# A decoder layer's ternary network: int8-valued rows and activations transposed by DMA in place of TensorE

**Profiler page.** The page is one execution under the profiler, slowest core; times in us unless marked ns, Lnnn a source line. Parts: engine busy times, 40 slices in busy tenths (PEclk is TensorE's granted clock), DMA queues, the critical chain, the costliest instruction groups (busy, mean ns, idle before and its releaser), DMA issues.

```text
span 3445.6 us, 89665 instructions
## 1 busy us (share of the span) xinstructions
PE 3182.5 (92%) x36060; PEld 2469.9 (72%) x36060; DVE 2642.6 (77%) x4830; ACT 1999.3 (58%) x4522; POOL 1233.6 (36%) x1128
## 2 busy tenths in 40 slices
PE   7998999998999879999999999999989999999996
PEld 4887888887889647777777777777756566565662
DVE  5776788888889658888888888888856666666666
ACT  2655566566777536766777676667754434344351
POOL 0444421146665543433433433443122122131312
PEclk9999999999999889999999999999999999999997
DMA  3566554446554545555455445544340000000000
GB/s 98 180 182 209 180 166 157 128 131 192 171 160 134 158 112 124 125 127 131 119 135 129 118 124 127 135 116 107 105 172 25 25 32 19 32 25 25 31 13 19
DMA packets 371721, 387.42 MB, mean 112 GB/s; under 512 B 196999, under 2 KB 279051, under 8 KB 370158
## 3 DMA queue, kind: packets, MB, share of 16 engines
q1 hardware_dynamic: 371054, 381.43, 39.4%
q10 hardware_dynamic: 256, 0.26, 0.0%
HBM read 239.72 MB, written 109.52 MB: 101 GB/s over the span
## 4 chain that ended last, share of the span: by engine, by line
PE 64%; DMA 10%; DVE 9%; SPq 7%; ACT 4%; issue 3%; POOL 2%; ACTq 0%; POOLq 0%; DVEq 0%
PE at_ps L746 23%; PE at_ps L1388 8%; PE at_ps L1368 7%; PE at_ps L890 5%; PE at_ps L870 5%; PE at_ps L833 4%; DMA self_spill<-at_proj 3%; PE at_ps L1426 2%; PE at_ps L1415 2%; DVE at_mx_cross L953 2%; DMA causal_spill<-at_proj 2%; DMA at_w_first<-cross_spill 2%; PE at_ps L775 2%; SPq L702 2%; PE at_ps L845 2%
## 5 line engine op out<-in xcount | busy, mean ns | idle before, releaser
L960 DVE TENSOR_TENSOR at_p<-at_ps,at_p 125x448 f16<-125x448 f32 (+1 forms) x1280 | 781.0, 616 | 183.1 <-ACT at_ps L913 173.6
L912 ACT ACTIVATE at_p<-at_ps 125x448 f16<-125x448 f32 (+1 forms) x1280 | 697.6, 545 | 379.6 <-PE at_ps L870 360.3
L913 ACT ACTIVATE at_ps<-at_ps 125x448 f32<-125x448 f32 (+1 forms) x1280 | 700.3, 547 | 0.0
L953 DVE TENSOR_REDUCE at_mx_cross<-at_ps 128x1 f32<-128x750 f32 x512 | 475.9, 930 | 60.7 <-PE at_ps L833 59.5
L1033 POOL TENSOR_TENSOR at_o_sum<-at_o_raw 128x256 f32<-128x256 f32 x192 | 121.3, 632 | 913.8 <-ACT at_o_raw L919 913.7
L870 PE MATMUL at_ps<-at_stacks 97*112 97x224 f16 (+2 forms) x1792 | 339.0, 258 | 21.6 <-DMA at_stacks<-at_mrow 20.0
L890 PE MATMUL at_ps<-at_values,at_p 112*128 112x33 f16 (+3 forms) x7168 | 315.8, 185 | 13.6 <-ACT at_o_raw L919 7.5
L905 ACT ACTIVATE at_proj<-at_ps 128x448 f16<-128x448 f32 (+2 forms) x320 | 154.6, 483 | 268.3 <-PE at_ps L746 268.2
L956 DVE TENSOR_REDUCE at_mx<-at_ps 128x2 f32<-128x448 f32 x512 | 304.0, 610 | 6.7 <-PE at_ps L845 5.3
L890 PEld LDWEIGHTS at_ps<-at_values,at_p 112*128 112x128 f16 (+1 forms) x7168 | 284.5, 97 | 33.8 <-ACT at_o_raw L919 10.2
L1368 PE MATMUL at_ps<-at_xt,at_early 128*128 128x256 f16 x1792 | 301.5, 275 | 5.5 <-ACT at_w_first L1450 4.4
(11 more groups left out here) (210 smaller groups left out, 6911.4 us busy)
## 6 DMA issues: line engine op xcount, KB each, us to landing
at_x_res<-x SPq DMA_DIRECT2D x124, 256.0 KB, 2.9
cross_spill<-at_proj SPq DMA_DIRECT2D x64, 487.0 KB, 2.9
at_x_rows<-x SPq DMA_DIRECT2D x92, 256.0 KB, 4.4
at_prep<-bit SPq DMA_DIRECT2D x32, 512.0 KB, 4.6
at_early<-ctx SPq DMA_DIRECT2D x32, 512.0 KB, 4.2
at_stacks<-cross_spill SPq DMA_DIRECT2D x64, 243.5 KB, 3.6
causal_spill<-at_proj SPq DMA_DIRECT2D x64, 224.0 KB, 2.0
at_stacks<-causal_spill SPq DMA_DIRECT2D x128, 112.0 KB, 2.2
```

The costliest lines, as they stand in the source:

```text
L912: act.activation(mem.p_hi[0:self.KC, n % 4, :], scores, ACT.Exp, scale=EXP_SCALE)
L913: act.activation(scores, scores, ACT.Exp, scale=EXP_SCALE).then_inc(self.exp_done, 1)
L953: dve.tensor_reduce(self.mx[:, at, t, h:h + 1], mem.ps_qk[:, :, 0:self.KT // 2], AX.XY, ALU.max).then_inc(self.max_done, 1)
L960: dve.tensor_tensor(mem.p_lo[0:self.KC, n % 4, :], mem.ps_st[0:self.KC, self.st_bank(b, g, n), 0:2 * T], mem.p_hi[0:self.KC, n % 4, :], AL ...
```

**Timings so far.**

| | before |
|---|---|
| time, median of 3 | 3447.51 us (3444.95 to 3449.84) |
| the profiled execution | 3447.34 us, its span 3445.6 us |
| TensorE busy | 3182.5 us (92%), weight loads 2469.9 us |
| VectorE, ScalarE, GpSimd busy | 2642.6, 1999.3, 1233.6 us |
| granted TensorE clock, mean | 0.973 of full |
| DMA in the last ten of 40 slices | 0 tenths busy, at most 32 GB/s |
| TensorE transposes of these rows (L1407) | 560, median 219 ns each |
| VectorE copies behind them (L1554) | 75, 128x1024 f16 in about 0.68 us |

**Computes.**

```python
def act_quant(x):
    scale = 127.0 / jnp.clip(jnp.max(jnp.abs(x), axis=-1, keepdims=True), 1e-05)
    return jnp.clip(jnp.round(x * scale), -128.0, 127.0) / scale
def bitlinear(x, w, b):                    # rmsnorm, 8-bit rows, ternary weights
    return jnp.einsum('bsd,fd->bsf', act_quant(rmsnorm(x)), weight_quant(w)) + b
...
x = layernorm(x + causal_self_attention(x))        # x: 16 x 224 x 512, LoRA projections
h = self_attention(x); y = ln1(x + h)
h = cross_attention(y, ctx); y = ln2(y + h)        # ctx: 16 x 750 x 512
h = relu(y @ fc1_w + fc1_b) @ fc2_w + fc2_b        # 512 -> 2048 -> 512
y = ln3(y + h)
x = layernorm(x + y)
h = gelu(bitlinear(x, w1, b1), approximate=False)  # 512 -> 2048
x = layernorm(x + bitlinear(h, w2, b2))            # 2048 -> 512
```

**Patch.** Jobs "xq" and "h" are gone from TensorE and VectorE. SyncE issues a transposing DMA from SBUF to SBUF in their place, one per tile: 128x512 f16 (128 KB) for x, 128x2048 f16 (512 KB) for the activations. The product of batch b - 2 moves into step b, behind f0. The transposes of the next batch's x (fx0, fx1, still on TensorE, f32) move ahead of c1, the second layer's last tile. In `end` the same replacement is made.

```diff
@@ class FeedForward, __init__ @@
-        self.G_JOBS = ["xq"] + [f"g{n}" for n in range(2 * self.FB)] + [f"h{n}" for n in range(self.FC // 4)]
+        self.G_JOBS = [f"g{n}" for n in range(2 * self.FB)]
+        self.xqt_in, self.hqt_in = ([sem(f"{name}{t}") for t in range(2)] for name in ("xqt_in", "hqt_in"))
@@ step @@
         for n in range(self.FC // 2):
-            if late and n == self.FC // 2 - 1:
-                yield of("xq", b - 1)
             for part in range(4):
                 yield of(f"f{n}", b, (0, 1), part)
-
-            chain = ("norm5", "apply5", "x5", "x_scale", "x_round") if b > 1 else (
-                "apply3", "norm5", "apply5", "x5", "x_scale", "x_round")
-            if late and n < len(chain):
+            if later and n == 0:
+                yield of("norm5", b - 1)
+                yield from self.product(b - 2)
+
+            chain = (None, "apply5", "x5", "x_scale", "x_round", "xq in") if b > 1 else (
+                "apply3", "norm5", "apply5", "x5", "x_scale", "x_round", "xq in")
+            if late and n < len(chain) and chain[n] is not None:
                 yield of(chain[n], b - 1)
...
+        yield of("fx0", b + 1)
+        yield of("fx1", b + 1)
         if late:
             yield of("h_scale", b - 1)
             yield of("h_round", b - 1)
+            yield of("hq in", b - 1)
         yield of("z", b, (0,))
-        if b == 0:
-            yield of("fx0", b + 1)
-            yield of("fx1", b + 1)
         yield of("c1", b, (1,))
         yield of("z", b, (1,))
-        if late:
-            for n in range(self.FC // 4):
-                yield of(f"h{n}", b - 1)
         yield of("norm3", b)
         if b > 0:
-            yield of("fx0", b + 1)
-            yield of("fx1", b + 1)
-        if b > 0:
             yield of("apply3", b)
-        if late:
-            for t in range(2):
-                yield of(f"d{t}", b - 1, (t,))
-                yield of("z2", b - 1, (t,))
-            yield of("bias2", b - 1)
+
+    def product(self, b):
+
+        for t in range(2):
+            yield self, f"d{t}", b, (t,), 0
+            yield self, "z2", b, (t,), 0
+        yield self, "bias2", b, (0, 1), 0
@@ end @@
-        yield from (old(f"h{n}", 0, 1) for n in range(self.FC // 4))
-        yield from (of("xq", 0), of("z", 1), of("norm3", 1), old("d0", 0), of("apply3", 1), of("norm5", 1), of("apply5", 1),
-                    old("z2", 0), of("x5", 1), old("d1", 1), of("x_scale", 1), of("x_round", 1), old("z2", 1),
-                    old("bias2", 0, 1))
...
+                    old("hq in", 0, 1))
+        yield from (of(kind, 0) for kind in ("norm5", "apply5", "x5", "x_scale", "x_round", "xq in"))
+        yield from (of("z", 1), of("norm3", 1), old("d0", 0), of("apply3", 1), of("norm5", 1), of("apply5", 1),
+                    old("z2", 0), of("x5", 1), old("d1", 1), of("x_scale", 1), of("x_round", 1), of("xq in", 1),
+                    old("z2", 1), old("bias2", 0, 1))
...
-        yield from (of("d0", 0), of("h_scale", 1), of("h_round", 1))
+        yield from (of("d0", 0), of("h_scale", 1), of("h_round", 1), of("hq in", 1))
@@ sync @@
+        elif kind == "xq in":
+            for t in tiles:
+                sp.wait_ge(self.x_dve, self.done("x_dve", "x_round", b, t))
+                if b > 0:
+                    sp.wait_ge(self.g_full, self.g_index[f"g{self.FB * t + self.FB - 1}", b - 1, t] + 1)
+                sp.dma_start(self.xqt[:, :, t * P:(t + 1) * P], self.xq[:, t, :], transpose=True).then_inc(self.xqt_in[t], 16)
+        elif kind == "hq in":
+            for t in tiles:
+                sp.wait_ge(self.h_dve, self.done("h_dve", "h_round", b, t))
+                wait(sp, self.d_full, 2 * (b - 1) + t + 1 if b > 0 else 0)
+                sp.dma_start(self.hqt[:, :, t * P:(t + 1) * P], self.hq[t], transpose=True).then_inc(self.hqt_in[t], 16)
@@ tensor @@
-            if kind == "xq" or kind[0] == "h":
...
-                    for c in range(4):
-                        last = pe.transpose(out[:, c * ROWS + t * P:c * ROWS + (t + 1) * P],
-                                            src[:, (c0 + c) * P:(c0 + c + 1) * P], mem.ident16[:, :])
...
+            pe.wait_ge(self.xqt_in[t], 16 * (b + 1))
...
-            pe.wait_ge(self.g_free, self.g_index[f"h{FC // 4 - 1}", b, t] + 1)
+            pe.wait_ge(self.hqt_in[t], 16 * (b + 1))
@@ vector @@
+            if b < self.last:
+                wait(dve, self.z2_done, 2 * b)
...
-        elif kind == "xq" or kind in self.G_JOBS and kind[0] == "h":
...
-            dve.tensor_copy(dst[:, :, t0:t1], src[:, :, t0:t1]).then_inc(self.g_free, 1)
```

More of the change, by code:

```diff
@@ L1228, in old @@
             return self, kind, self.last - 1, tiles, 0
-        yield from (of("z", 0), of("c1", 1), of("norm3", 0), old("h_scale", 0, 1), of("apply3", 0), old("h_round", 0, 1))
-        yield from (of(kind, 0) for kind in ("norm5", "apply5", "x5", "x_scale", "x_round"))
-        yield from (old(f"h{n}", 0, 1) for n in range(self.FC // 4))
-        yield from (of("xq", 0), of("z", 1), of("norm3", 1), old("d0", 0), of("apply3", 1), of("norm5", 1), of("apply5", 1),
-                    old("z2", 0), of("x5", 1), old("d1", 1), of("x_scale", 1), of("x_round", 1), old("z2", 1),
-                    old("bias2", 0, 1))
+        yield from (of("z", 0), of("c1", 1), of("norm3", 0), old("h_scale", 0, 1), of("apply3", 0), old("h_round", 0, 1),
+                    old("hq in", 0, 1))
[3 more added lines that the diff above has]
+                    old("z2", 1), old("bias2", 0, 1))
         for n in range(self.FB):
@@ L1239, in end @@
                 yield of(f"gelu{n - 1}", 0)
-        yield of("xq", 1)
         for n in range(self.FB, 2 * self.FB):
@@ L1243, in end @@
             if n == self.FB:
-                yield from (of(f"gelu{n - 1}", 0), of("h_scale", 0), of("h_round", 0))
-        yield from (of(f"h{n}", 0) for n in range(self.FC // 4))
+                yield from (of(f"gelu{n - 1}", 0), of("h_scale", 0), of("h_round", 0), of("hq in", 0))
         yield from (of(f"gelu{n}", 1) for n in range(self.FB, 2 * self.FB))
-        yield from (of("d0", 0), of("h_scale", 1), of("h_round", 1))
+        yield from (of("d0", 0), of("h_scale", 1), of("h_round", 1), of("hq in", 1))
         yield from (old("last", 0, 1), old("apply6", 0, 1))
-        yield from (of(f"h{n}", 1) for n in range(self.FC // 4))
         yield from (of("z2", 0), of("bias2", 0), of("d1", 1), of("last", 0), of("apply6", 0), of("z2", 1), of("bias2", 1),
@@ L1396, in tensor @@
             wait(pe, self.g_free, index - 1)
-            if kind == "xq" or kind[0] == "h":
[L1398 to L1405, removed]
-                    for c in range(4):
-                        last = pe.transpose(out[:, c * ROWS + t * P:c * ROWS + (t + 1) * P],
-                                            src[:, (c0 + c) * P:(c0 + c + 1) * P], mem.ident16[:, :])
[L1409 to L1416, removed]
+            t, f = tiles[0], int(kind[1]) % FB
+            if b == 0 and kind == "g0":
+                pe.wait_ge(self.w1_in, 16)
+            pe.wait_ge(self.xqt_in[t], 16 * (b + 1))
+            for c in range(DC):
+                last = pe.matmul(mem.ps_g[:, bank, :], self.xqt[:, c, t * P:(t + 1) * P],
+                                 self.w1[:, c, 512 * f:512 * (f + 1)], start=c == 0, stop=c == DC - 1)
             last.then_inc(self.g_full, 1)
@@ L1454, in scalar @@
             for t in tiles:
+                wait(act, self.xqt_in[t], 16 * b)
                 last = act.activation(self.xq[:, t, :], self.x5(b)[:, t, :], ACT.Square,
@@ L1463, in scalar @@
             act.wait_ge(self.gelu_done, 2 * FB * b + k + 1)
+            wait(act, self.hqt_in[t], 16 * b if k % FB == 0 else 0)
             act.activation(self.hq[t][:, 512 * (k % FB):512 * (k % FB + 1)], hg, ACT.Square,
```

**Outcome.** Change in run time: -0.33%.

The changed kernel takes 3443.29 us in the median (3433.70 to 3457.48, 17 runs). Timed beside the kernel before on the same chips it has a ratio of 0.9967 with a 95% interval from 0.9953 to 0.9981: about 11 us faster, where 39 had been forecast. The profiled execution after is 6.9 us shorter than that of before (spans 3438.7 and 3445.6 us).

What follows compares the result with a forecast made beforehand. TensorE was taken as the bound, its matmuls filling the chain nearly without a gap. From 3447.5 us, 37 us of transposes and copy waits and 3 us of VectorE copies gave 3407; predicted 3408 us, range 3393 to 3445.

Steps and rivals of the forecast that it cites:

- the wait for the DMA: Moved second product: the only cost the forecast added; two 512 KB transfers have 6.3 and 9.8 us, so both are hidden.
- The term of the steady batches (37 us): Feed-forward batches ahead of the tail: 12 hidden blocks at 2.59 us plus 13 of x at 0.45 us are saved.
- Rounded some 1 us later: Hidden rows on VectorE: ready some 1 us after 2944.13, say 2945.3, because the next batch's x goes first.
- the first transfer: First tile's 512 KB transposing DMA before the moved product: 6.3 us available, hidden if near the plain load's 4.6 us.
- The speed of the DMA: Transposing DMAs of 512 KB: assumed near the 4.6 us in which a plain load of that size landed.
- The feared case: Transposing DMA far slower, 10 us per 512 KB: a 10 us wait in 12 batches, about 3528 us; slower given 0.18.
- The tail (3 us forecast): Older copies leave VectorE's chain, for perhaps 3 us; the last transfer was expected just to fit its wait.
- the last wait, 5.6 us: Tail, from the last hidden tile's rounding (3426.88) to its product (3432.45): 5.6 us, which a transfer just fits.

**Why the prediction was wrong.**

The change replaced TensorE's transposes of rounded rows, and VectorE's copies of them, by transposing DMAs, and moved the second product behind the next batch's first job. The forecast was 3408 us (3393 to 3445): 37 us from the steady batches, 3 us from the tail. Measured were 3443.29 us and a ratio of 0.9967 (0.9953 to 0.9981), about 11 us. The median lies inside the range, the side was right, and the size of the gain was wrong by a factor of more than three. That the side was right is luck: it came from the tail alone, and the steady batches, which were to bring 37 us, lost 3.

**The main cause, and the step that failed.** For the moved product the forecast's sum added one thing, the wait for the DMA, and took it as hidden. What else moves with the product was put at nothing. But the move brought GpSimd's addition of the second bias, which follows the product, from several microseconds ahead of VectorE's normalizing pass to 0.07 us ahead of it. With both running at once, the pass took 3.02 us instead of 1.00 in 11 of 12 batches. ScalarE takes its work in order and stood behind that pass, idle for 2.8 us, the PSUM banks of the first layer stayed full, and TensorE idled 2 us in 11 batches of 12. In four of these its clock then fell to 1.2 GHz for a few microseconds; a fifth fall followed a wait of 2.3 us for the DMA. With that addition alone held back until the pass was done, the kernel took 0.9898 of the time before (0.9867 to 0.9929), the pass 1.00 us, and TensorE's wait in the first layer shrank from 18.3 to 0.4 us in ten batches.

The Trainium skill, page "SBUF — State Buffer", section "SBUF: two separate sides", says that VectorE and GpSimd share a pair of ports as an exclusive lock, which the one that starts first keeps for its whole instruction; on VectorE's side the section names operations in a two-port mode and those with two inputs from SBUF. By that rule, if it covers this pass, the pass should stand until the addition ends, and the trace agrees: the addition ended at 2908.20 us, and the first of the two tiles, which normally takes 0.54 us, took 2.57 us and ended 0.3 us after it. The runs show the collision and that taking it away cures it. That it is this port, and not something else that the two engines share, rests on the page, and no trace shows in which mode the pass ran.

**The term of the steady batches (37 us) was removed as forecast and then spent again.** The transposes and the wait for copies are gone, 0.45 + 2.59 = 3.04 us per batch. But a steady batch took 61.5 us instead of 61.2. Over eleven steady batches, measured between the stores of their results, 33 us went out. In came 20.3 us of waits in the first layer (ten times 2), 8.1 us of waits of the product for its DMA, 0.9 us of waits for the DMA of the rows and 6.8 us of lower clock (four falls of 1.7 us): 36.1 us, a net loss of 2.7, where the stores show 3.0. With the addition held back, the eleven batches together took 25.4 us less than in the changed kernel, mostly 58.8 us each, so that 2.4 of the 3.04 us were real.

**"Rounded some 1 us later" was mis-sized.** The next batch's x now goes first on VectorE. The delay of 1 us that was forecast is about the length of VectorE's own two subtractions (1.3 us). They wait for four ScalarE copies of 0.6 us each, which wait for the transposes, so rounding ended 3.6 us later against the second layer's first tile (10.4 us behind it instead of 6.8). The time left for the first tile's DMA was about 4 us where 6.3 had been forecast, its landing took 4.4, and the product waited about 0.6 us in nearly every batch, once 2.3, when the landing took 6.2. So the first transfer was not hidden; for the second one TensorE did not wait. The program itself holds the first one back: VectorE signals only once, after both tiles are rounded. In one batch the first tile was rounded at 2886.60 us and its DMA issued at 2887.76. With a signal of its own it could start some 1.1 us sooner, more than the usual wait of 0.6; that is an estimate from these rows, and no run tried it. This was not the main loss: with the rounding put ahead of x again the wait for the DMA was gone and the kernel was no faster, 1.0005 of the time before (0.9990 to 1.0019), since the wait in the first layer grew to 3.0 us per batch. That kernel still had the collision in every batch.

**The speed of the DMA was right.** The feared case, 10 us per transfer, did not occur: 4.4 and 4.9 us for 512 KB, 2.4 us for 128 KB. The Trainium skill, page "Advanced Engine Details and Errata", section "X-Bar Transpose (TRN2)", calls such transfers as fast as plain ones, and the trace agrees: a plain load of 512 KB took 4.6 us.

**The tail (3 us forecast) gave 10.3 us.** It shrank from 86.7 to 76.3 us, and with the tail's transposes alone moved to the DMA it was 76.7 us, the whole kernel at 0.9976 (0.9960 to 0.9992). The forecast put the last wait, 5.6 us, at no gain, and it became 4.3. It gave 3 us for VectorE's copies, and the chain of before has 2.8 us of them ahead of the last rounding, but also 3.1 us of TensorE's transposes, which the forecast put at nothing in the tail. In all the last rounding ended 8.3 us sooner; the 2.4 us beyond these two are not traced to single steps. The last product was 0.7 us shorter.

**What stays open.** Not every idle time of 2 us was followed by a lower clock, and nothing here tells which will be. In the changed kernel, and in the one with the addition held back, one transposing transfer landed in 6.2 us instead of 4.4. With the rounding put early as well, it was one plain load of the skip rows that took 5.0 us instead of 2.9. With the addition held back, alone or with early rounding, such a landing made a batch of 58.8 us one of 62.1, with the fall of the clock behind it; its cause is not known. A chain of rows that is mostly 0.6 to 0.8 us too late per batch remains even without the collision and with early rounding.

**What to carry to other kernels.**

When an instruction moves, list what follows it on the other engines, and look what runs there at the new time: here a bias addition of 2.35 us, mentioned nowhere in the plan, landed on a VectorE pass and gave back, with the falls of the clock behind it, most of what the change had saved in the steady batches. One added wait that makes the side work come after the critical pass, not ahead of it, brought that back. And for work put ahead in an in-order queue, count its whole chain over the other engines, not its own duration.

**What the runs showed of the hardware.**

- A float32 pass of VectorE over 128x512, SBUF to SBUF, takes 0.54 us alone and 2.57 us when GpSimd's addition over 128x1024 (2.35 us) began 0.07 us ahead of it, in 11 of 12 batches. VectorE's subtraction of two SBUF tensors, 0.69 us alone, took 2.21 us beside GpSimd's addition of the skip rows in the kernel with the rounding ahead of x.
- Transposing DMAs from SBUF to SBUF in f16 landed in 2.4 us for 128x512 and 4.4 to 4.9 us for 128x2048, issued by SyncE beside a busy TensorE; one of the latter took 6.2 us.
- Idle times of 2.0 to 2.3 us on TensorE were followed by a granted clock of 1.2 GHz in 5 of 12 batches, at a cost of 8.5 us in all; in the kernel before, with idle times of 0.5 us, there was none in the same stretch.
